# New phases for the ball pipeline, and the product of probabilities and values in the middle of a step

## The diff under test

The phases of many side jobs move by a few steps, their order within a step changes on VectorE, on GpSimd and on TensorE, the product for the values of a tile follows that for its queries and keys directly, and the product of probabilities and values stands in the middle of TensorE's step rather than at its end. The instructions themselves are the same ones. The core of the diff (the parts are, in order: the tables of phases and of banks, the roots on GpSimd, ScalarE's, VectorE's and TensorE's loops); on VectorE the chain that updates the rows (`update`, `step_length`, `step_factors`, `applied`, `row_norms`, `row_angles`, `row_variances`, `rows2`, `result`) also moves one to three steps earlier:

```diff
-            F1 = {37: (0,), 38: (1,), 39: (2, 3), 41: (4, 5), 42: (6, 7)}
+            F1 = {37: (0, 1), 39: (2, 3), 41: (4, 5), 43: (6, 7)}
...
                 if tile_due(G, 1) is not None:
                     yield "qk", tile_due(G, 1)
+                    yield "v", tile_due(G, 1)
...
-                if tile_due(G, 1) is not None:
-                    yield "v", tile_due(G, 1)
...
-                for kind, after in (("u", -23), ("m1", 21), ("m2", 22), ("r1", 27), ("r2", 30), ("u2", 33), ("n1", 51), ("n2", 52)):
+                for kind, after in (("m1", 21), ("n1", 51), ("u2", 31), ("r1", 25), ("r2", 27), ("n2", 52), ("u", -23), ("m2", 21), ("f", 45)):
...
-                if tile_due(G, 4) is not None:
-                    yield "h", tile_due(G, 4)
-                if at(G, 45) is not None:
-                    yield "f", at(G, 45)
+                if tile_due(G, 2) is not None:
+                    yield "h", tile_due(G, 2)
...
-                    if tile_due(G, 3) is not None:
-                        head_squares(tile_due(G, 3))
+                    if tile_due(G, 2) is not None:
+                        head_squares(tile_due(G, 2))
...
-                    if tile_due(G, 6) is not None:
-                        limit_heads(tile_due(G, 6))
-                    if tile_due(G, 2) is not None:
-                        projected(tile_due(G, 2))
+                    if tile_due(G, 5) is not None:
+                        limit_heads(tile_due(G, 5))
                     if group_due(G, 1) is not None:
                         divide(group_due(G, 1))
...
-                    if tile_due(G, 4) is not None:
-                        ask_heads(tile_due(G, 4))
+                    if tile_due(G, 1) is not None:
+                        projected(tile_due(G, 1))
+                    if at(G, 21) is not None:
+                        step_limit(at(G, 21), "m1", "m2")
                     if at(G, 45) is not None:
                         ask_hidden(at(G, 45))
...
+                    if tile_due(G, 2) is not None:
+                        ask_heads(tile_due(G, 2))
                     if group_due(G, 0) is not None:
                         invert(group_due(G, 0))
...
                     if tile_due(G, 1) is not None:
                         heads(tile_due(G, 1), "qk", 0, 2 * D)
+                        heads(tile_due(G, 1), "v", 2 * D, 3 * D)
...
-                    if at(G, 35) is not None:
-                        turn_rows2(at(G, 35))
-                    if tile_due(G, 1) is not None:
-                        heads(tile_due(G, 1), "v", 2 * D, 3 * D)
+                    if at(G, 33) is not None:
+                        turn_rows2(at(G, 33))
+                    if attends(G):
+                        values(G)
                     if group_due(G, 0) is not None:
                         row_sums(group_due(G, 0))
...
                     if among(G, F2):
                         second(*among(G, F2))
-                    if attends(G):
-                        values(G)
```

More of the change, by code:

```diff
@@ L1129, in side_jobs @@
                     yield "ur", tile_due(G, 0)
-                if at(G, 35) is not None:
-                    yield "fu0", at(G, 35)
-                    yield "fu1", at(G, 35)
-                if tile_due(G, 1) is not None:
-                    yield "v", tile_due(G, 1)
+                if at(G, 33) is not None:
+                    yield "fu0", at(G, 33)
+                    yield "fu1", at(G, 33)
                 if group_due(G, 0) is not None:
@@ L1194, in squares_due @@
                 for p in range(2):
-                    if at(G, 31 + p) is not None:
+                    if at(G, 28 + p) is not None:
                         for t in (2 * p, 2 * p + 1):
-                            yield "u2", at(G, 31 + p), t
+                            yield "u2", at(G, 28 + p), t
                 if among(G, YS):
@@ L1249, in _ @@
                         gates2(b + 1)
-                    b = at(G, 59)
+                    b = at(G, 56)
                     if b is not None:
@@ L1387, in _ @@
                         turned_rows(tile_due(G, 0))
-                    if tile_due(G, 3) is not None:
-                        head_squares(tile_due(G, 3))
+                    if tile_due(G, 2) is not None:
+                        head_squares(tile_due(G, 2))
                     if tile_due(G, 7) is not None:
                         queries(tile_due(G, 7))
-                    if at(G, 35) is not None:
-                        turned_rows2(at(G, 35))
+                    if at(G, 33) is not None:
+                        turned_rows2(at(G, 33))
                     if rows_due(G):
@@ L1400, in _ @@
                     for p in range(2):
-                        if at(G, 31 + p) is not None:
-                            row_squares2(at(G, 31 + p), 2 * p)
-                            row_squares2(at(G, 31 + p), 2 * p + 1)
+                        if at(G, 28 + p) is not None:
+                            row_squares2(at(G, 28 + p), 2 * p)
+                            row_squares2(at(G, 28 + p), 2 * p + 1)
                     if among(G, YS):
                         output_squares(*among(G, YS))
[L1406 to L1411, removed]
+                    if at(G, 22) is not None:
+                        hyperbolic(at(G, 22), th1_ask, th1_ok)
+                    if at(G, 26) is not None:
+                        logarithm(at(G, 26))
+                    if at(G, 53) is not None:
+                        hyperbolic(at(G, 53), th2_ask, th2_ok)
                     if among(G, F1):
@@ L1707, in _ @@
                         take(group_due(G, 0))
-                    if tile_due(G, 6) is not None:
-                        limit_heads(tile_due(G, 6))
-                    if tile_due(G, 2) is not None:
-                        projected(tile_due(G, 2))
+                    if tile_due(G, 5) is not None:
+                        limit_heads(tile_due(G, 5))
                     if group_due(G, 1) is not None:
                         divide(group_due(G, 1))
-                    if at(G, -23) is not None:
-                        ask_rows(at(G, -23))
                     if at(G, 21) is not None:
@@ L1718, in _ @@
                         ask("m1", at(G, 21), YA2[:, at(G, 21) * NT:at(G, 21) * NT + NT], EPS * EPS)
[L1719 to L1743, removed]
                     if at(G, 51) is not None:
@@ L1746, in _ @@
                         ask("n1", at(G, 51), YA2[:, at(G, 51) * NT:at(G, 51) * NT + NT], EPS * EPS)
+                    if at(G, 31) is not None:
+                        ask_rows2(at(G, 31))
+                    if at(G, 46) is not None:
+                        limit_hidden(at(G, 46))
+                    if among(G, YS):
+                        output_rows(*among(G, YS))
+                    for p in range(2):
+                        if at(G, 19 + p) is not None:
+                            update(at(G, 19 + p), p)
@@ new lines, in _ @@
+                    if at(G, 22) is not None:
+                        step_length(at(G, 22), "m2", th1_ask)
+                    if at(G, 23) is not None:
+                        step_factors(at(G, 23), th1_ok)
+                    if at(G, 24) is not None:
+                        applied(at(G, 24))
+                    if at(G, 25) is not None:
+                        row_norms(at(G, 25))
+                    if at(G, 26) is not None:
+                        row_angles(at(G, 26))
+                    if at(G, 27) is not None:
+                        row_variances(at(G, 27))
@@ L1747, in _ @@
+                    if at(G, 28) is not None:
+                        row_scales(at(G, 28))
+                        rows2(at(G, 28), 0)
+                        rows2(at(G, 28), 1)
+                    if at(G, 29) is not None:
+                        rows2(at(G, 29), 2)
+                        rows2(at(G, 29), 3)
+                    if at(G, 32) is not None:
+                        limited_rows(at(G, 32))
                     if at(G, 52) is not None:
                         step_limit(at(G, 52), "n1", "n2")
+                    if at(G, 53) is not None:
+                        step_length(at(G, 53), "n2", th2_ask)
@@ L1749, in _ @@
                     if at(G, 54) is not None:
-                        step_length(at(G, 54), "n2", th2_ask)
+                        step_factors(at(G, 54), th2_ok)
                     if at(G, 55) is not None:
-                        step_factors(at(G, 55), th2_ok)
+                        result(at(G, 55), 0)
                     if at(G, 56) is not None:
-                        result(at(G, 56), 0)
-                    if at(G, 59) is not None:
-                        result(at(G, 59), 1)
+                        result(at(G, 56), 1)
@@ L1757, in _ @@
+                    if at(G, -23) is not None:
+                        ask_rows(at(G, -23))
                     if at(G, -21) is not None:
@@ L1760, in _ @@
```

(7 more changed lines are left out.)

## The computation

```python
xn = layer_norm(logmap0(x))
xm = expmap0(xn * (1 + sc_msa) + sh_msa)
q, k, v = (_to_heads(plin(xm, w, b)) for w, b in ((w_q, b_q), (w_k, b_k), (w_v, b_v)))
qt, kt, vt = (logmap0(q), logmap0(k), logmap0(v))
scores = jnp.einsum('bhqd,bhkd->bhqk', qt, kt) / math.sqrt(HD)
attn = jax.nn.softmax(scores, axis=-1)
out_h = expmap0(jnp.einsum('bhqk,bhkd->bhqd', attn, vt))
attn_out = plin(_from_heads(out_h), w_o, b_o)
x = mobius_add(residual, expmap0(g_msa * logmap0(attn_out)))
residual = x
xm = expmap0(layer_norm(logmap0(x)) * (1 + sc_mlp) + sh_mlp)
ff = plin(plin(xm, w_f1, b_f1), w_f2, b_f2)
return mobius_add(residual, expmap0(g_mlp * logmap0(ff)))
```

## Where the time went without the edit

| | |
|---|---|
| median of 3 runs | 3808.9 us (3806.93 to 3816.92) |
| profiled execution, its own time | 3806.83 us |
| its span in the trace | 3804.7 us |
| mean granted TensorE clock | 0.956 of full speed |
| PE busy | 3407.3 us, 90% of the span |
| DVE busy | 2125.5 us, 56% |
| ACT busy | 1643.2 us, 43% |
| POOL busy | 650.1 us, 17% |
| first and last score matmul of the ball block (line 1806) | 1296.9 and 2150.4 us |

### Its profile

How to read it: one execution, slowest core, us unless ns; L and a number is a source line. 1 busy time by engine, 2 the same in 40 slices (tenths; PEclk the granted TensorE clock), 3 DMA queues, 4 the chain that set the end, 5 groups by cost and what they waited for, 6 DMA issues and landing times. The chain is left out here.

```text
span 3804.7 us, 51021 instructions
## 1 busy us (share of the span) xinstructions
PE 3407.3 (90%) x18088; PEld 1918.1 (50%) x18088; DVE 2125.5 (56%) x6120; ACT 1643.2 (43%) x3155; POOL 650.1 (17%) x266
## 2 busy tenths in 40 slices
PE   8999999999983587777788867999999999999998
PEld 3555555555551233433444444555555555555554
DVE  3334334334353345566556576777777777777773
ACT  2333333333331255444444424655555555555552
POOL 0000000000001544344433221111111111111110
PEclk9999999999996799889999988999999999999999
DMA  4010111011003000000000003000000000000000
GB/s 161 31 59 29 37 59 37 32 55 53 8 14 118 3 6 7 8 10 14 6 12 10 12 18 124 17 22 20 20 25 22 22 20 26 26 26 29 21 27 20
DMA packets 77550, 120.46 MB, mean 32 GB/s; under 512 B 10313, under 2 KB 66532, under 8 KB 72050
## 3 DMA queue, kind: packets, MB, share of 16 engines
q1 hardware_dynamic: 77298, 117.20, 9.0%
HBM read 96.16 MB, written 16.83 MB: 30 GB/s over the span
## 5 line engine op out<-in xcount | busy, mean ns | idle before, releaser
L2576 PE MATMUL wps<-w_wqkv,w_hT 128*128 128x512 f32 x768 | 378.4, 617 | 3.2 <-DMA w_wo<-in_wwo 3.2
L2198 POOL TENSOR_TENSOR w_rn<-w_n,w_mhalf 128x16 f32<-128x16 f32 x64 | 187.6, 2931 | 1096.5 <-DVE w_n L2376 1096.5
L2614 PE MATMUL wps<-w_xnT,w_w 128*128 128x512 f32 (+1 forms) x768 | 351.5, 598 | 24.5 <-DVE w_xnT L2439 20.3
L1267 POOL TENSOR_TENSOR bb_routh<-bb_rinh,b_expo 128x51 f32<-128x51 f32 x32 | 272.3, 8508 | 229.4 <-DVE bb_rinh L1478 229.4
L2226 ACT ACTIVATE w_pr<-w_sm,w_nmx,w_rn 128x256 f32<-128x256 f32 (+1 forms) x512 | 286.5, 562 | 10.0 <-DVE w_nmx L2357 9.4
L1298 ACT ACTIVATE bb_pr<-bb_ps 128x1024 f32<-128x1024 f32 x128 | 131.1, 1024 | 326.0 <-PE bb_ps L1806 325.5
L603 PE MATMUL ps<-xT,rw 128*128 128x512 f32 x512 | 245.5, 602 | 0.0
L2614 PEld LDWEIGHTS wps<-w_xnT,w_w 128*128 128x128 f32 (+1 forms) x768 | 133.2, 178 | 217.3 <-issue 193.7
L619 PE MATMUL ps<-hid,rw 128*128 128x512 f32 x512 | 240.7, 592 | 0.0
L2213 ACT ACTIVATE w_pT<-wps 128x512 f32<-128x512 f32 (+1 forms) x128 | 69.6, 544 | 329.5 <-PE wps L2523 329.5
L2576 PEld LDWEIGHTS wps<-w_wqkv,w_hT 128*128 128x128 f32 x768 | 137.8, 192 | 132.2 <-issue 127.1
(11 more groups left out here) (314 smaller groups left out, 6695.2 us busy)
## 6 DMA issues: line engine op xcount, KB each, us to landing
rw<-in_ew SPq DMA_DIRECT2D x32, 1024.0 KB, 6.8
w_xa<-xs SPq DMA_DIRECT2D x16, 512.0 KB, 3.9
w_xin<-xs SPq DMA_DIRECT2D x64, 128.0 KB, 3.8
xT<-in_xT SPq DMA_DIRECT2D x8, 512.0 KB, 3.6
xres<-in_x SPq DMA_DIRECT2D x32, 128.0 KB, 2.2
x<-x1t SPq DMA_DIRECT2D x32, 128.0 KB, 1.7
b_x<-x SPq DMA_DIRECT2D x1, 4096.0 KB, 14.2
bb_mod<-ada SPq DMA_DIRECT2D x16, 256.0 KB, 3.1
```

Source lines behind the costliest of these rows:

```text
L1267: g.tensor_tensor(routh[:], rinh[:], expo[:, 1, 0:HW], ALU.pow).then_inc(root_ok, 1)
L2198: g.tensor_tensor(rn[:, i % 2, t], n2[:, n % 2, 1], mhalf[:], ALU.pow).then_inc(nr_ok, 1)
L2576: ins = te.matmul(to, hT[:, i % 2, k, t * P:(t + 1) * P], wqkv[:, i // B, k, s * 512:(s + 1) * 512], start=(k == 0), stop=(k == KD - 1))
L2614: ins = te.matmul(to[0:n], w1[:, i // B, k, lo:lo + n], xnT[:, k], start=(k == 0), stop=(k == KD - 1))
```

## Expected

The prediction took TensorE to set the pace, busy some 80 us of each 100, the rest mostly one wait. Its terms, 96 - 35 + 20, gave about 81 us less: 3728 us, range 3680 to 3790.

## Measured

Change in run time: -1.4%.

The changed kernel takes 3757.55 us in the median (3755.13 to 3758.99) against 3809.02 us: 51.5 us less, a ratio of 0.986 with an interval of 0.9843 to 0.9878.

The account below looks back on a forecast made before the run.

Parts of the forecast that it names:

- At least nine tenths of the 106.8 us go: TensorE's wait before the spreading transposes, for the query and key eviction: 96 us of its 106.8 us should go.
- that link: Query and key eviction queued on VectorE behind GpSimd's 8.50 us power and the head scaling, holding TensorE's bank; 106.8 us.
- 25 us given back for the uncovered inversion: Row sums end their step, so the probability and value product no longer covers the inversion: 0.8 us on 32 groups.
- 10 for VectorE's other work: VectorE's other work before the inversion of the row sums may cost 10 us.
- strongest way to the other side: VectorE's reordered chains ahead of eviction and inversion hold TensorE 4 us in 32 groups: 128 us, 3841 us; slower 0.07.
- 20 us for a steadier clock: A steadier TensorE could hold a higher granted clock, counted as 20 us gained.
- The two neighbouring stretches of 100 us: Profile stretches of the kernel before, with TensorE clocks 0.97 and 0.86, cited for the 20 us clock gain.
- The two waits that the sum named: TensorE's waits for the query and key eviction (96 us gained) and for the inversion (35 us given back with VectorE's work).

## Review

### Why the prediction was right, and where it was not

The main cause of the gain: TensorE's wait for the eviction of queries and keys, 106.8 us, is gone, since the eviction now ends VectorE's step before and its bank no longer comes free behind GpSimd's 8.50 us power on the head norms. Nearly half of that came back as a wait of the same transposes for the inverted row sums, 54.3 us instead of 6.8, because VectorE works in order and has row work in front of the inversion. Over the stretch of the scores TensorE's time without work fell from 165 to 89 us. Putting only the head chain back (the product for queries, keys and values, its eviction, the squares, the power and the scaling of the heads) brought a 139.4 us wait for the eviction and 3878.75 us; moving only three pieces of row work behind the inversion cut the 54.3 us to 17.3 and the time from 3757.55 to 3710.71 us.

- **Direction and range** were right: 3728 us forecast in 3680 to 3790, 3757.55 us measured, 51.5 us saved where 81 were forecast.
- **"At least nine tenths of the 106.8 us go"** was right for that wait, and so was its reason, two whole steps between the power and its answer instead of one: nothing of it is left.
- **Taking that link apart as if it stood by itself** was wrong. With the head chain alone moved the kernel took 3807.51 us, the time of before: the power, asked for at its new place, then held GpSimd in front of two small roots (62.3 us of VectorE's time) and of the sums of hidden squares, and through ScalarE the scores stood 41.1 us, 12.9 before. TensorE's time without work fell by 25 us, and its busy time rose by 23 at a granted clock of 0.90. With GpSimd's queue cleared as well the kernel still took 3796.32 us, with 72.1 us of waiting for the inverted row sums, in front of which the trace shows old row work. Some of the rest of the change is needed to keep the gain, though all of it without the head chain cost 67 us; which of its new phases and orders are needed was not run one by one.
- **"25 us given back for the uncovered inversion, 10 for VectorE's other work"** had the wrong shares and was too small. The wait for the reciprocals of the row sums grew from 6.8 to 54.3 us, 47.5 us against 35. With the product of probabilities and values put back behind the row sums it stayed at 58.3 us, so within the change the product's new place uncovers none of it; VectorE's row work makes at least 54.3 - 17.3 = 37 us of it. That is the prediction's strongest way to the other side, VectorE's reordered row chains in front of eviction and inversion at 4 us in each of 32 groups: it held in two of four groups of a ball, at 4.47 and 3.73 us.
- **"20 us for a steadier clock"** failed. The granted clock from first to last score is 0.92 before and after, and TensorE's busy time rose by 10 us. The two neighbouring stretches of 100 us that it was read from, 0.97 and 0.86, were no measure of what a shorter wait gives: the change took away long pauses, but two of some 4 us stay in a ball. With three pieces of row work behind the inversion (60 us without work in all) the clock did rise, to 0.95.
- **Left out: the drain.** Behind the last score the block needs 145 us instead of 129, 16 us more, of which 8.5 us are busy time at a lower clock (0.79 against 0.88). There the trace of the kernel after has TensorE waiting for the addition of the bias to a hidden block:

```profile
2129.00 6.16 PE L1882 MATMUL bb_ps<-bb_uT,bb_wf 128*128 128x512 f32 x8 [8.12 <-DVE bb_fT L1662]
```

In front of that addition VectorE works through the step factors of two balls and half a result (2117.7 to 2128.2 us). In the kernel before the step factors of one ball stand there, and the wait at the same product is 2.48 us. The drain took 129 and 130 us where the row phases were the old ones (only the product moved, only the head chain moved), 137 us where only two roots and the hidden blocks moved with the head chain, and 141 to 145 us in all four kernels with the new row phases, so it comes with the new phases; no kernel was run that changes this place alone.

In the sum: 76 us of time without work saved where 61 were forecast (96 - 35), 10 us of busy time lost where 20 were to be gained, and 16 us of drain that the sum did not have. The two waits that the sum named give 106.8 - 47.5 = 59 us; the other 17 come from waits that it did not name, and that they helped is luck. The largest of these fell from 16.8 to 2.9 us (line 1874 before, 1871 after), while the wait before the scores rose from 16.3 to 29.0 us.

The title's second half, the product of probabilities and values in the middle of a step, is not what made the kernel faster. Alone it cost 52.8 us; within the change, the kernel without it took 3745.21 us against 3757.55, with intervals that overlap a little.

### What to carry to other kernels

When a wait is one link of a pipeline with in-order engines, ask what stands next in each queue it passes: freeing the head chain was worth 121 us within the rest of the change, where the other queues are arranged for it, and nothing without. In a step in which another engine waits for a short result, order the long work of the producer behind it; that reordering gave 46.8 us, with 7.5 us of new waiting elsewhere. And look at the granted clock behind each of TensorE's pauses, since equal sums of pauses came with 54 us of difference in busy time.

### What the runs showed of the hardware

The granted clock can cost time that no sum of pauses shows. With the product of probabilities and values alone moved, TensorE's time without work stayed the same (165 and 166 us), its clock fell from 0.92 to 0.86 of the full one, and the kernel took 52.8 us longer. A pause of 3.14 us in the same place left the clock at full speed in one of these kernels (four transposes in 0.66 us) and not in the other (1.11 us).

VectorE's short operations were stretched while GpSimd added. In the timeline after, the scaling of 51 norms at line 885 takes 0.89 us and the minimum at line 890 takes 1.19 us, while GpSimd's additions of squares (2.69 us for two) run; the shortest of each are 178 and 207 ns. Line 890 ends at 1610.44 us, just behind the additions (1610.39 us). Over the block the means of these two rose from 358 and 366 ns to 452 and 527 ns, an estimated 31 x 255 ns = 8 us more that stand in front of the inversion. The Trainium skill, "SBUF — State Buffer", section "Who interferes with whom", says that a VectorE instruction with two SBUF inputs contends with a GpSimd instruction that reads SBUF, over a shared pair of ports that acts as an exclusive lock. For the additions and line 890 the trace agrees. For the power it does not: in the kernel before, an operation of line 890 with two such inputs ran at its usual length 1.5 us into a power that lasted from 1800.71 to 1809.21 us; why is not shown here:

```profile
1802.24 0.16 DVE L890 TENSOR_TENSOR b_cols<-b_cols 128x4 f32<-128x4 f32 x1
```
